# Storing weight tables in another order, and moving the statistics of two channels

## The edit

Table 0 is spread first and stored whole. Of tables 1 and 2, 4 channels go first instead of 16, and the rest follows after the first weight load. Every row is stored as four pieces. GpSimd's memsets wait for the one store of table 0. On VectorE the statistics of channel 4 move from the end of period 0 to period 1, where those of channel 5, spread over the period before, are taken right behind them in one stretch.

```diff
-    FIRST = 16
+    FIRST, PIECES = 4, 4
...
-            for lv in (1, 0, 2):
+            def store_table(lv, c0, c1, signal):
+                n = TABLE[lv] // PIECES
+                src = PLACE[lv][c0:c1, 0:TABLE[lv]].rearrange("c (k n) -> c k n", n=n)
+                sp.dma_start(table[lv].ap()[c0:c1, :].rearrange("c (k n) -> c k n", n=n), src).then_inc(signal[lv], 16)
+
+            sp.wait_ge(spread[0], 1)
+            store_table(0, 0, C, table_first)
+            for lv in (1, 2):
                 sp.wait_ge(spread[lv], 1)
-                sp.dma_start(table[lv].ap()[0:FIRST, :], PLACE[lv][0:FIRST, :]).then_inc(table_first[lv], 16)
+                store_table(lv, 0, FIRST, table_first)
             sp.wait_ge(pads_clear, 4)
             for lv in range(LV):
                 sp.wait_ge(table_first[lv], 16)
             load_tw(0)
-            for lv in range(LV):
-                sp.dma_start(table[lv].ap()[FIRST:C, :], PLACE[lv][FIRST:C, :]).then_inc(table_in[lv], 16)
+            for lv in (1, 2):
+                store_table(lv, FIRST, C, table_in)
 
             sp.wait_ge(table_in[1], 16)
...
                 if ch + 1 == FIRST:
-                    for lv in range(LV):
+                    for lv in (1, 2):
                         sp.wait_ge(table_in[lv], 16)
...
             pool.wait_ge(table_first[0], 16)
-            pool.wait_ge(table_in[0], 16)
...
+            spread_table(0)
             dve.wait_ge(edges_clear, 2)
             spread_table(1)
-            spread_table(0)
...
-                stats = ch > 0 and not past_end(ch + 4)
+                stats = ch > 1 and not past_end(ch + 4)
...
                 if stats:
                     last = chan_stats(ch + 4, 5, 8)
+                if ch == 1:
+                    chan_stats(4, 0, 8)
+                    last = chan_stats(5, 0, 8)
                 if fresh:
                     stats_mean(last, group_of(ch) + 1)
                 final(ch, 3)
...
                 if ch == 0:
                     chan_stats(3, 0, 8)
-                    chan_stats(4, 0, 8)
```

## What the kernel has to compute

```python
for i in range(3):
    co = haar2d(cur)                      # 4 bands, half the size
    cur = co[:, :, 0]
    flat = dwconv(co.reshape(B, C * 4, h, w), wconv_w[i]) * wscale[i]
    level_coeffs.append(flat.reshape(B, C, 4, h, w))
next_ll = zeros
for i in reversed(range(3)):
    next_ll = ihaar2d(level_coeffs[i].at[:, :, 0].add(next_ll))
base = dwconv(x, base_w) * base_scale + base_b
return base + next_ll                     # reference: x + this(group_norm(x))
```

## Baseline

| | |
|---|---|
| time, median of 3 runs | 1997.07 us (1996.16 to 2005.6) |
| profiled execution: its own time | 1987.04 us |
| profiled execution: span | 1985.3 us |
| TensorE matmul busy | 1816.1 us, 91% |
| VectorE busy | 1469.2 us, 74% |
| ScalarE, GpSimd busy | 971.7 us (49%), 961.4 us (48%) |
| DMA, 16 engines, first 170 us | 32.05 MB, mean 189 GB/s |
| stores of tables, first part (16 channels) | 480 KB (table 0), 579 KB (1), 579 KB (2) |
| stores of tables, rest (80 channels) | 2400 KB, 2895 KB, 2895 KB |
| one load of an input quarter of a channel | 392 KB |

### One profiled run, no edit

The page is one execution under the profiler, slowest core; times in us unless marked ns, Lnnn a source line. Parts: engine busy times, 40 slices in busy tenths (PEclk is TensorE's granted clock), DMA queues, the critical chain, the costliest instruction groups (busy, mean ns, idle before and its releaser), DMA issues.

```text
span 1985.3 us, 92774 instructions
## 1 busy us (share of the span) xinstructions
PE 1816.1 (91%) x41696; PEld 1655.2 (83%) x41696; DVE 1469.2 (74%) x2790; ACT 971.7 (49%) x1520; POOL 961.4 (48%) x966
## 2 busy tenths in 40 slices
PE   0589999999999999999999999999999999999997
PEld 0478888888888888888888888888888888888886
DVE  6278777877777777777777777777877787777764
ACT  6345545454545454545454545454554545454542
POOL 0045454554455454545454545454545454545554
PEclk9999999999999999999999999999999999999999
DMA  7856666666666666666666666666666666666643
GB/s 158 258 147 183 197 186 188 190 185 201 170 190 187 200 180 198 182 189 170 203 178 193 174 192 179 195 186 193 182 199 178 192 188 186 186 188 188 185 119 107
DMA packets 148217, 364.79 MB, mean 184 GB/s; under 512 B 24656, under 2 KB 61520, under 8 KB 147536
## 3 DMA queue, kind: packets, MB, share of 16 engines
q1 hardware_dynamic: 147824, 358.86, 63.1%
HBM read 194.56 MB, written 164.20 MB: 181 GB/s over the span
## 4 chain that ended last, share of the span: by engine, by line
PE 43%; issue 27%; POOL 21%; ACT 3%; DMA 2%; DVE 2%; SPq 0%; DVEq 0%; POOLq 0%
PE O L680 25%; POOL X L319 17%; PE A L680 9%; PE S L673 8%; POOL N L310 4%; DVE XL L552 1%; ACT XH L373 1%; ACT XN L391 1%; ACT EC L359 1%; PE S L706 1%; DMA table<-EC 1%; DMA table<-XHL 1%; DMA out<-X 1%; PE S L653 0%; PE S L693 0%
## 5 line engine op out<-in xcount | busy, mean ns | idle before, releaser
L680 PE MATMUL O<-TW,XHL 128*128 128x192 f16 (+3 forms) x24192 | 1163.3, 217 | 18.9 <-issue 11.6
L680 PEld LDWEIGHTS O<-TW,XHL 64*128 64x128 f16 (+1 forms) x24192 | 1007.9, 95 | 101.7 <-issue 77.1
L319 POOL TENSOR_TENSOR X<-X,N 112x448 f32<-112x448 f32 x762 | 763.8, 1042 | 7.5
L310 POOL TENSOR_TENSOR N<-N 112x448 f32<-112x448 f32 x192 | 194.1, 1032 | 947.4 <-ACT N L404 947.4
L568 DVE SCALAR_TENSOR_TENSOR X<-O,X 112x896 f32<-112x896 f32 (+2 forms) x480 | 478.2, 996 | 70.7 <-PE O L680 67.1
L367 ACT ACTIVATE XHL<-S 128x448 f16<-128x448 f32 x672 | 334.8, 542 | 398.5 <-PE S L673 299.7
L545 DVE TENSOR_TENSOR XHL<-S,XHL 128x448 f16<-128x448 f32 x672 | 394.6, 618 | 117.8 <-ACT XHL L367 114.8
L504 DVE BATCH_NORM_STATS2 ST<-X 112x6 f32<-112x448 f32 x768 | 437.2, 612 | 5.2 <-DMA X<-in_x 4.9
L673 PE MATMUL S<-ident,XN 112*128 112x112 f32 x2688 | 338.4, 264 | 88.9 <-DVE XL L552 56.0
L680 PE MATMUL A<-TW,XH 64*128 64x80 f16 (+5 forms) x8256 | 398.4, 198 | 4.8 <-issue 4.5
L391 ACT ACTIVATE XN<-X,NB,RG 112x1024 f32<-112x1024 f32 (+1 forms) x288 | 397.2, 1379 | 1.3 <-DVE SQ L540 1.3
(11 more groups left out here) (57 smaller groups left out, 298.1 us busy)
## 6 DMA issues: line engine op xcount, KB each, us to landing
X<-in_x SPq DMA_DIRECT2D x384, 392.0 KB
out<-X SPq DMA_DIRECT2D x384, 392.0 KB
TW<-table SPq DMA_DIRECT2D x384, 72.0 KB, 2.4
TW<-table SPq DMA_DIRECT2D x384, 30.0 KB, 3.1
table<-X SPq DMA_DIRECT2D x1, 2895.0 KB, 23.8
table<-EC SPq DMA_DIRECT2D x1, 2895.0 KB, 34.5
table<-XHL SPq DMA_DIRECT2D x1, 2400.0 KB, 14.2
table<-X SPq DMA_DIRECT2D x1, 579.0 KB, 15.8
```

The lines of the kernel that those rows point to most:

```text
L310: op = nc.gpsimd.tensor_tensor(v, v, n, ALU.add)
L319: op = nc.gpsimd.tensor_tensor(v, v, n, ALU.add)
L680: op = nc.tensor.matmul(bank, lhs, rhs, start=not begun[0], stop=True, skip_group_check=True)
```

## Expected

TensorE was taken to set the length of the evenly running periods, unchanged; only the first 130 us were affected. Period 1 starting 6 us sooner less 6 us for statistics gave 0 us, so 1996.5 us, range 1988 to 2004 us.

## Timing with the edit

Run time went up by 1.9%.

The changed kernel takes 2036.53 us (median of 4 runs, 2034.14 to 2037.78); the kernel before takes 1996.62 us (median of 4, 1994.83 to 2005.6). The ratio is 1.0189, 95% interval 1.0157 to 1.0221: slower by 40 us. The profiled execution took 2036.61 us, its span is 2034.8 us.

What follows compares the result with a forecast made beforehand.

Steps and rivals of the forecast that it cites:

- The memsets and period 0: Kernel start: memsets begin once the early store lands, estimated at 43 to 46 us; period 0 near 56 us, 18 us sooner.
- The rests of the tables: Stores after the early part: 5.7 in place of 8.4 MB at 320 GB/s, ending some 7 us sooner.
- Period 1 was to start near 98 us: Weight tiles of period 1, queued behind all table stores and twelve input loads: period 1 starts 6 us sooner.
- the empty stretch of about 8 us: Early transfers: an empty stretch of about 8 us, of which 3 to 5 us were expected to stay; most of the gain.
- The moved statistics: VectorE, between fourth transpose group and mean: sixteen statistics, 8.5 us in one stretch; TensorE waits about 6 us, once.
- The way to the slower side: Kernel start: whole table 0 lands only at 50 us, period 1 starts at 102 us, statistics cost 9 us; 2004 us.

## Review

### Why the prediction was wrong

The forecast was no change, 1996.5 us (1988 to 2004); measured were 2036.53 us. The main cause is that the late stores of the weight tables, with 92 rows each, ran on four of the sixteen DMA engines, at 109 GB/s in place of some 320. Step by step:

- The memsets and period 0 were to start some 18 us sooner. Right: period 0 starts at 54.4 us in place of 74.3, 19.9 us sooner. The store of table 0 landed earlier (37.8 us) than the 43 to 46 us that were estimated.
- The rests of the tables, put at 5.7 in place of 8.4 MB, were to move at the 320 GB/s of before and so end 7 us sooner. This is the step that failed, and the main cause of the slowdown. They moved at 109 GB/s, on 25.0% of the 16 DMA engines. The rate of before was taken for a property of the stores; it was one of a store of 80 rows. The rests now have 92 rows, and a store of 92 rows is shared out over four engines. With 90 rows in place of 92 (six channels stored ahead in place of four), and nothing else changed, the rate was 284 GB/s on 90.7% of the engines and the kernel took 2011.26 us, 25 us less. With only the split into 4 and 92 rows brought into the kernel before, it took 2051.72 us (one run), 56 us more. The rule can be read beforehand in the Trainium skill, "DMA: Bandwidth & Descriptors", under "Why a DMA increments its semaphore by 16 and not by 1"; the traces agree with it for 80 rows (100.1%), 90 (90.7% and, in a second kernel, 93.4%) and 92 (25.0%). The bytes were wrong as well, by less: the two rests are 2 x 3329.2 KB, 6.8 MB, since 92 rows and not 80 remain. The 1.6 MB that are left out of them are 5 us at 320 GB/s, as much as the longer early part costs, so the 7 us were not there at the old rate either.
- Period 1 was to start near 98 us, since its weight tiles are queued behind all stores and the input loads. The place was right, the size wrong: this wait ends last, but at 135.2 us. The slow stores also hold up the input loads behind them: issuing these twelve took 33.8 us in place of 15.4, and TensorE waited 61.3 us for its tiles in place of 5.5. At that time the rest of table 2, 3.4 MB, is still being stored, which at 109 GB/s takes 31 us. From 86 to 120 us, in slices of 0.85 us, the rate first rises to over 300 GB/s and then falls back for most of the time to 87 to 174 GB/s, as if the loads' shares on the other twelve engines were soon done and those on the busy four had to wait; no view here shows the engines one by one.

```profile
DMA  3295985959959866044042240856422404354788
GB/s 131 65 267 219 242 360 139 305 216 375 377 215 377 316 221 271 8 174 174 0 174 87 87 174 0 212 198 259 191 87 87 174 0 174 87 134 173 266 270 261
```

- Of the empty stretch of about 8 us ahead of the rests, 3 to 5 us were to be gained. Also wrong: nothing was. The first weight load waits until table 0 and the first parts of tables 1 and 2 have landed. These three stores landed about 5 us apart in both kernels, at 33.4, 38.2 and 42.9 us before and at 37.8, 43.3 and 48.1 us now, although the second and third have shrunk from 480 and 579 KB to 145 KB each. So the rests are issued at 52.5 us in place of 47.3, and even where they are fast (90 rows) the input loads start at 71.6 us, as before (71.8). For this reason period 1 gains nothing from a change without the fault of 92 rows: with six channels ahead and the statistics put back the kernel took 2001.65 us, 1.0027 of before (1.0008 to 1.0045), and its period 1 started at 105.6 us (104.2 before). The head start of period 0 turns into 22.8 us of waiting for the tiles.
- The moved statistics were to cost TensorE 4 to 8 us, once, in period 1. About right: 5.6 us of waiting for the mean and a granted clock of 0.71 and 0.60 between 155 and 165 us; period 1 is 7.7 us longer than before. Put back, with six channels ahead, the time fell by 9.6 us, of which the traces show 5.4 in period 1.

The account of the 40 us: 31.0 us until period 1 and 7.7 us in it. With 90 rows in place of 92 GpSimd's first sum of period 1 comes at 109.3 us, only 1.6 us later than before, so 29.4 of the 31.0 us are the stores on four of sixteen engines. Most of the 7.7 us is the sixteen statistics in one stretch (5.4 us between the two kernels that differ in them alone). The way to the slower side that the prediction named, 2004 us, had the late landing and the statistics, and not the engines. The four pieces of each row changed nothing: with whole rows the kernel took 2037.59 us (one run), and a packet of the stores was 37 KB, a whole row, in both.

### What to carry to other kernels

Before the number of rows of a transfer is changed, look at its divisors: 92 rows ran on 4 engines and 90, by their share of 90.7 and 93.4%, on 15, and a rate read from the old shape holds only for one that uses as many engines. The share of 16 engines in a stretch of the DMA view shows it at once: a steady 25.0% with a full queue is not a slow memory but four engines. And a head start for one stage is worth only what the next stage's inputs allow: follow the transfer that the second period waits for before counting the gain of the first.

### What the runs showed of the hardware

- One engine of the four moved 109 / 4 = 27 GB/s with rows of 37 KB, against 330 / 16 = 21 GB/s for each when all sixteen worked. So an engine among few was faster by a third, which is far from making up for the twelve that stood idle.
- First parts of 145 KB (4 rows) of tables 1 and 2, issued at 23.8 and 27.2 us behind the 2.9 MB of table 0 (17.6 us), landed at 43.3 and 48.1 us, 5.5 and 10.3 us after it (37.8 us). In the kernel before, the first parts of 16 rows of the three tables, issued at these same times, landed at 33.4, 38.2 and 42.9 us, and with 4 rows each the last of them landed at 42.9 us again. So neither their bytes nor their rows set these landings; what keeps them some 5 us apart was not isolated.
- After 61 us without work TensorE started period 1 at a granted clock of 0.50 (1.2 GHz) from 133 to 140 us and had 0.99 from 140 to 145 us; in the kernel before the clock was 0.74 from 104 to 110 us. GpSimd's first sum of the period comes 3.5 us after TensorE's start in both (135.16 to 138.66 and 104.17 to 107.66 us), so the long wait costs little beyond itself.
